# A recurrence step's gate: h's chunk 1 as one fp32 product, and the gate bias moved into the tanh

## Chip, cores and metric

One core of one Trainium2 chip. The metric is the device time of one execution in microseconds (us). Before the change the median of three runs is 439.58 us (438.99 to 439.74).

## What is computed

x has 32 batches of 256 tokens of width 256. Two residual layers follow one another. The first (an adapter MLP whose low-rank weights come from the conditioning vector) gives z = x + out for every token at once. The second walks along the tokens, one after the other:

```
Wh = W[:, :D]
Wz = W[:, D:]
leak = 1.0 - alpha

def step(h, z_t):
    gate = jax.nn.sigmoid(h @ Wh.T + z_t @ Wz.T + b)
    h_new = jnp.tanh(h * leak + gate * z_t)
    return (h_new, h_new)
...
x = x + _L1_cond_ref(cond_1024, x, L1_cond_W, L1_cond_b, L1_cond_alpha)
```

The kernel takes sigmoid(a) as (1 + tanh(a/2))/2, so that ScalarE needs the one table with tanh and gelu.

## The kernel before

Features lie on the partitions, in C = 2 chunks of 128; a token step has B = 32 columns. The 256 steps stand in NBLK = 16 blocks of TB = 16 steps; a block's 512 columns of gate sums fill one PSUM bank per chunk (`pre_gate`, two sets that alternate). Each engine has its instructions in an order written out by hand: for every step (n, s) first the recurrence's own, then `side_work(s, n)`, a piece of the MLP or of z's share of the gates for a later block.

One step goes round the engines so; t = 16n + s.

- **PE**, `step` (L430 to L451): h of step t-1 comes as two fp16 parts, `h_hi` and `h_lo` (h minus h_hi); `wh_part` holds Wh's two fp16 parts. Into each gate chunk m go h_hi of both chunks k times both weight parts (8 products, L442), then h_lo times the high part (4 products, L448). The last one of a gate chunk counts up `gate_in`.
- **ACT**, `gate_tanh` (L600 to L609): per chunk a tanh of the 32 columns, scaled by a register, which waits for `gate_in` and for `leaked`.
- **DVE**, `scan` (L741 to L751): per chunk one scan over pairs of columns that computes leak times h plus gate times z.
- **ACT**, `state_tanh` (L611 to L616): per chunk `h_hi` (fp16, L615) and then `h_all` (the same tanh in fp32, L616).
- **DVE**, a side piece, then `rest_of_h` (L757: `h_lo` for both chunks) and `leak` (L739: next step's leak times h, for both chunks, counted by `leaked`).

The gate bias stands in `pre_gate` from the start of a block: `gate_bias` (L347) multiplies a constant row of ones by the bias in three bf16 rows (`b_part`), once per chunk and block, in side work of steps 1 and 2. DVE makes those rows at the start (L856 to L863).

`early_side_work` on ACT puts a gelu between the gate tanh and the state tanh in steps 0, 14 and 15.

Of the kernel before, what the change touches and what calls it, by code (L numbers as in the profile page):

```python
# [7 lines left out]
BF16 = mybir.dt.bfloat16  # L8
F16 = mybir.dt.float16
F32R = mybir.dt.float32r  # L10
ACT = mybir.ActivationFunctionType
ALU = mybir.AluOpType
AX = mybir.AxisListType

P = 128
# [12 lines left out]
def build(nc, x, cond, small, Wt, up, down_in, w1_in, W2, b, out):  # L28
    B, D = cond.shape
    C = D // P  # L30
    R = 8
    TB = 512 // B
    NBLK = x.shape[0]
    T = NBLK * TB
    TOK = B * TB
# [7 lines left out]
    with ExitStack() as ctx:  # L43
        def sb(name, shape, dt=F32):
            return ctx.enter_context(nc.sbuf_tensor(name, shape, dt))
# [12 lines left out]
        pre, gl = ([pre_bank[c][:, i * 2 * B:(i + 1) * 2 * B].rearrange("p (b j) -> p b j", j=2) for c in range(C)]  # L58
                   for i in range(2))
# [11 lines left out]
        ones_bf = sb("ones_bf", [P, TOK], BF16)  # L71
        b_rows = sb("b_rows", [P, D])
        b_rest = sb("b_rest", [P, D])
        b_hi = sb("b_hi", [P, D], BF16)
        b_mid = sb("b_mid", [P, D], BF16)
        b_part = sb("b_part", [P, D], BF16)
# [22 lines left out]
        small_sb = sb("small_sb", [P, 4 * C + C * B + 4 * C * R])  # L99
        cols = small_sb[:, 0:4 * C].rearrange("p (i c) -> p i c", c=C)  # L100
        condT = small_sb[:, 4 * C:4 * C + C * B].rearrange("p (c b) -> p c b", c=C)
        biasT = small_sb[:, 4 * C + C * B:].rearrange("p (q c r) -> p q c r", q=4, c=C)
        leak_col = sb("leak_col", [P, C])
        cT = sb("cT", [P, C, B])
# [17 lines left out]
        s_cond_in, s_small, s_b, s_w, s_up, s_down, s_w1 = (sem(n) for n in (  # L122
            "cond_landed", "small_landed", "b_landed", "w_landed", "up_landed", "down_landed", "w1_landed"))
        s_w2 = [[sem(f"w2_landed{i}{k}") for k in range(C)] for i in range(4)]
        s_zero = sem("zeroed")
# [29 lines left out]
        gate_in, gate_out = sem("gate_in"), sem("gate_out")  # L155
        pre_made = sem("pre_made")
        hi_made, h_made, lo_made = sem("hi_made"), sem("h_made"), sem("lo_made")
        leaked = sem("leaked")
# [7 lines left out]
        def wait(eng, s, value):  # L166

            if value > 0:
                eng.wait_ge(s, value)

# [94 lines left out]
        def _(pe):  # L265
# [49 lines left out]
            def parts_product(cols, w_hi, w_lo, src_hi, src_lo, m, k, part, start=False):  # L315
                product(cols, w_lo if part == "lh" else w_hi, src_lo if part == "hl" else src_hi, m, k, start=start)
# [30 lines left out]
            def gate_bias(n, m):  # L347
                wait(pe, gate_out, 2 * TB * (n - 1))
                pe.matmul(pre_gate[n % 2][m][:, :], b_part[:, m * P:(m + 1) * P], ones_bf[:, :],  # L349
                          start=True, stop=False, skip_group_check=True)  # L350

# [7 lines left out]
            def gate_z(n, m, k, part):  # L359

                made = z_lo_made if part == "hl" else z_hi_made
                pe.wait_ge(made, 4 * (n - 1) + 2 * (2 - k))
                parts_product(pre_gate[n % 2][m][:, :], wz_hi, wz_lo, z_hi[:, k, :], z_lo[:, k, :], m, k, part)
# [6 lines left out]
            def side_work(s, n):  # L370
# [4 lines left out]
                if mid and s == 1:  # L375
                    up_base(n + 1, 1, 0, ("hh", "lh", "hl"))
                    gate_bias(n + 1, 0)
                if mid and s == 2:
                    up_base(n + 1, 1, 1, ("hh", "lh", "hl"))
                    gate_bias(n + 1, 1)  # L380
# [53 lines left out]
            def step(n, s):  # L434
                t = TB * n + s
                if t == 0:
                    return
                for k in range(C):
                    pe.wait_ge(hi_made, 2 * (t - 1) + k + 1)
                    for m in range(C):  # L440
                        for w in range(2):
                            pe.matmul(pre_gate[n % 2][m][:, s * B:(s + 1) * B],  # L442
                                      wh_part[:, w, k, m * P:(m + 1) * P], h_hi[:, k, :],
                                      start=False, stop=False, skip_group_check=True)
                for k in range(C):
                    pe.wait_ge(lo_made, 2 * (t - 1) + k + 1)
                    for m in range(C):
                        mm = pe.matmul(pre_gate[n % 2][m][:, s * B:(s + 1) * B],  # L448
                                       wh_part[:, 0, k, m * P:(m + 1) * P], h_lo[:, k, :],
                                       start=False, stop=(k == C - 1), skip_group_check=True)  # L450
                        if k == C - 1:  # L451
                            mm.then_inc(gate_in, 1)
# [95 lines left out]
            pe.wait_ge(s_parts, 2)  # L548
            for m in range(C):
                gate_bias(0, m)  # L550

            for m in range(C):
                for k in range(C):
                    pe.matmul(pre_gate[0][m][:, 0:B], wT[:, k, m * P:(m + 1) * P], condT[:, k, :],
                              start=False, stop=False, skip_group_check=True)
# [3 lines left out]
            for k in (1, 0):  # L559
                for m in range(C):  # L560
                    mm = gate_z_f32(m, k, 0, stop=(k == 0))
                    if k == 0:
                        mm.then_inc(gate_in, 1)

            pe.wait_ge(s_parts, 4)
# [7 lines left out]
        def _(act):  # L573
# [25 lines left out]
            def gate_tanh(n, s):  # L599
                for c in range(C):  # L600


                    if c == 1:
                        act.wait_ge(leaked, 2 * (TB * n + s) + c + 1)
                    act.wait_ge(gate_in, 2 * (TB * n + s) + c + 1)
                    if c == 0:
                        act.wait_ge(leaked, 2 * (TB * n + s) + c + 1)
                    act.activation(gl[c][:, :, 0], pre_gate[n % 2][c][:, s * B:(s + 1) * B],  # L608
                                   ACT.Tanh, scale=gate_scale).then_inc(gate_out, 1)  # L609

            def state_tanh(n, s):  # L611

                for c in range(C):
                    act.wait_ge(pre_made, 2 * (TB * n + s) + c + 1)
                    act.activation(h_hi[:, c, :], pre[c][:, :, 1], ACT.Tanh, scale=0.5).then_inc(hi_made, 1)  # L615
                    act.activation(h_all[:, n % 2, c, s, :], pre[c][:, :, 1], ACT.Tanh, scale=0.5).then_inc(h_made, 1)  # L616

# [26 lines left out]
            act.wait_ge(s_zero, 1)  # L644
            for i in range(3):
                nc.scalar.dma_start(b_rows[32 * i:32 * i + 1, :],
                                    b.rearrange("(a d) -> a d", a=1)).then_inc(s_b, 16)
# [51 lines left out]
        def _(dve):  # L699
# [37 lines left out]
            def leak_h(c, state, n, s):  # L737

                dve.scalar_tensor_tensor(gl[c][:, :, 1], state, leak_col[:, c:c + 1],  # L739
                                         zp[:, n % 2, c, s, :, 1], ALU.mult, ALU.add).then_inc(leaked, 1)  # L740
# [12 lines left out]
            def rest_of_h(n, s):  # L753
                t = TB * n + s
                for c in range(C):
                    dve.wait_ge(h_made, 2 * t + c + 1)
                    dve.tensor_tensor(h_lo[:, c, :], h_all[:, n % 2, c, s, :], h_hi[:, c, :],  # L757
                                      ALU.subtract).then_inc(lo_made, 1)
# [34 lines left out]
            def link(ins):  # L793

                chain[0] += 1
                ins.then_inc(s_dve, 1)
                dve.wait_ge(s_dve, chain[0])

            dve.memset(b_rows[:, :], 0.0).then_inc(s_zero, 1)
# [18 lines left out]
            link(dve.memset(ones_bf[:, :], 1.0))  # L818
            link(dve.tensor_scalar(leak_col[:, :], cols[:, 3, :], -2.0, 2.0, ALU.mult, ALU.add))

# [34 lines left out]
            dve.wait_ge(s_b, 16 * 3)  # L855
            link(dve.memset(b_part[:, :], 0.0))  # L856
            link(dve.tensor_scalar(b_rows[:, :], b_rows[:, :], w_unit_col[:, 0:1], None, ALU.mult))
            link(dve.tensor_copy(b_hi[:, :], b_rows[:, :]))
            link(dve.tensor_tensor(b_rest[:, :], b_rows[:, :], b_hi[:, :], ALU.subtract))
            link(dve.tensor_copy(b_mid[:, :], b_rest[:, :]))  # L860
            link(dve.tensor_copy(b_part[0:1, :], b_hi[0:1, :]))
            link(dve.tensor_copy(b_part[32:33, :], b_mid[32:33, :]))
            dve.tensor_tensor(b_part[64:65, :], b_rest[64:65, :], b_mid[64:65, :], ALU.subtract).then_inc(s_parts, 1)  # L863
# [79 lines left out]
```

## Time and profile before

| | us |
|---|---|
| median of three runs | 439.58 |
| the profiled execution's own time | 438.86 |
| its span, first to last instruction | 437.0 |
| first scan starts / last scan starts | 45.11 / 433.43 |
| PE busy | 419.9 (96%) |
| PE weight loads busy | 292.0 (67%) |
| DVE busy | 363.5 (83%) |
| ACT busy | 263.1 (60%) |

Engines: PE is TensorE's matmuls, PEld its weight loads, DVE is VectorE, ACT is ScalarE. A share is busy time over the span. Matmuls overlap one another and their ends are modelled, so a PE that counts as busy need not be at its limit. The 2 us between the profiled execution's time and its span lie outside the program's own instructions.

### The profile page before, as it was taken

The page shows a single profiled execution, that of the slowest core. Times are in us where ns is not written, and L with a number is a line of the kernel's source. Part 1 is how long each engine was busy: PE and PEld are TensorE (multiplying, and loading weights), DVE is VectorE, ACT ScalarE, POOL GpSimd, SP SyncE. Part 2 cuts the span into 40 slices and gives each one's busy share as a digit, 9 for nine tenths or more (in the row PEclk, how much of TensorE's full clock was granted, in tenths as well). Part 3 has the DMA queues.
Part 4 walks back from the last instruction along what each step waited for, and adds up shares of the span by engine and source line. Part 5 has one row for each costly group of instructions (what it writes and reads, how often), then busy time and mean ns, then how long its engine had stood idle before and what let it go on. Part 6 is the DMA issues. An engine that isn't in the chain of part 4 may idle for free.

```text
span 437.0 us, 13552 instructions
## 1 busy us (share of the span) xinstructions
PE 419.9 (96%) x4567; PEld 292.0 (67%) x4583; DVE 363.5 (83%) x1833; ACT 263.1 (60%) x1736; POOL 27.8 (6%) x39
## 2 busy tenths in 40 slices
PE   6999999999999999999999999999999999998896
PEld 3447767667676767667776767666676767676674
DVE  3274888888888888888888888888888888888776
ACT  2023666676767666666766566666766666666543
POOL 2000001010100001010101000010101000010000
PEclk9999999999999999999999999999999999999957
DMA  7960236351624436361515436362515345160301
GB/s 285 423 287 1 97 97 99 94 96 25 135 44 111 85 99 97 99 97 45 122 32 127 70 98 98 97 99 83 97 34 130 49 109 86 50 98 2 49 3 50
DMA packets 11452, 42.66 MB, mean 98 GB/s; under 512 B 1491, under 2 KB 2166, under 8 KB 10358
## 3 DMA queue, kind: packets, MB, share of 16 engines
q0 software_dynamic: 4176, 15.21, 22.3%
q1 hardware_dynamic: 7200, 26.58, 17.6%
q8 instruction: 36, 0.59, 0.5%
q14 instruction: 34, 0.28, 0.2%
q10 hardware_dynamic: 6, 0.00, 0.0%
HBM read 18.19 MB, written 23.59 MB: 96 GB/s over the span
## 4 chain that ended last, share of the span: by engine, by line
PE 91%; DVE 3%; ACT 3%; issue 1%; DMA 1%; SPq 0%; DVEq 0%; ACTq 0%
PE mlp L299 25%; PE pre_gate L442 16%; PE pre_gate L448 13%; PE mlp L333 12%; PE pre_gate L299 11%; PE mlp L274 7%; PE mlp L368 2%; DVE pre L748 2%; ACT h_hi L615 1%; PE pre_gate L480 1%; ACT pre L608 1%; DMA xT<-in_x 1%; PE pre_gate L349 1%; PE pre L274 1%; PE pre_gate L333 0%
## 5 line engine op out<-in xcount | busy, mean ns | idle before, releaser
L748 DVE TENSOR_TENSOR_SCAN pre<-zp,pre 128x64 f32<-128x64 f32 x512 | 121.5, 283 | 43.1 <-ACT pre L608 42.9
L442 PEld LDWEIGHTS pre_gate<-h_hi,wh_part 128*128 128x128 f16 x2040 | 77.8, 97 | 81.0 <-ACT h_hi L615 76.8
L615 ACT ACTIVATE h_hi<-pre 128x32 f16<-128x32 f32 x512 | 96.1, 197 | 55.0 <-DVE pre L748 54.8
L608 ACT ACTIVATE pre<-pre_gate 128x32 f32<-128x32 f32 x512 | 73.6, 182 | 83.8 <-PE pre_gate L448 73.8
L442 PE MATMUL pre_gate<-h_hi,wh_part 128*128 128x32 f16 x2040 | 102.7, 179 | 9.7 <-ACT h_hi L615 8.5
L739 DVE SCALAR_TENSOR_TENSOR pre<-h_all,leak_col,zp 128x32 f32<-128x32 f32 x510 | 105.8, 252 | 0.0
L616 ACT ACTIVATE h_all<-pre 128x32 f32<-128x32 f32 x512 | 95.2, 193 | 0.0
L448 PE MATMUL pre_gate<-h_lo,wh_part 128*128 128x32 f16 x1020 | 85.4, 182 | 0.0
L757 DVE TENSOR_TENSOR h_lo<-h_all,h_hi 128x32 f16<-128x32 f32 x510 | 81.0, 186 | 2.7 <-ACT h_all L616 2.7
L299 PE MATMUL mlp<-xT,down 128*128 128x512 f32 x120 | 68.2, 653 | 2.4 <-DMA xT<-in_x 2.4
L448 PEld LDWEIGHTS pre_gate<-h_lo,wh_part 128*128 128x128 f16 x1020 | 55.9, 97 | 7.4
L333 PE MATMUL mlp<-v_sb,a1T 128*128 128x256 f32 x128 | 39.0, 409 | 0.0
L299 PE MATMUL pre_gate<-z_hi,wz_hi 128*128 128x512 f32 x60 | 33.6, 603 | 0.0
L333 PE MATMUL mlp<-u_sb,b2T 128*128 128x256 f32 x120 | 33.1, 399 | 0.0
L253 POOL DMA_DIRECT2D out<-z_lo x14 | 12.0, 856 | 324.4 <-DVE z_lo L733 324.4
L299 PE MATMUL pre_gate<-z_hi,wz_lo 128*128 128x512 f32 x60 | 32.4, 584 | 0.0
L711 DVE SCALAR_TENSOR_TENSOR zp<-xT,mlp 128x256 f32<-128x256 f32 x64 | 26.0, 409 | 4.5 <-PE mlp L333 4.5
L299 PE MATMUL mlp<-hid_hi,up_hi 128*128 128x512 f32 x60 | 28.9, 482 | 0.0
L589 ACT ACTIVATE z_hi<-zp 128x256 fp32r<-128x256 f32 x60 | 26.1, 434 | 1.8
L299 PE MATMUL mlp<-hid_lo,up_hi 128*128 128x512 f32 x60 | 24.8, 414 | 0.0
L733 DVE TENSOR_TENSOR z_lo<-zp,z_hi 128x256 fp32r<-128x256 f32 x60 | 24.4, 406 | 0.0
L727 DVE TENSOR_TENSOR hid_lo<-hid,hid_hi 128x256 fp32r<-128x256 f32 x60 | 24.3, 407 | 0.0
(122 smaller groups left out, 433.6 us busy)
## 6 DMA issues: line engine op xcount, KB each, us to landing
xT<-in_x SPq DMA_DIRECT2D x16, 512.0 KB, 4.1
w<-in_W SPq DMA_DIRECT2D x8, 1024.0 KB, 15.4
out<-h_all POOLq DMA_DIRECT2D x15, 512.0 KB, 5.4
out<-z_hi SPq DMA_DIRECT2D x14, 512.0 KB, 4.9
out<-z_lo POOLq DMA_DIRECT2D x14, 512.0 KB, 5.3
wT<-in_Wt SPq DMA_DIRECT2D x1, 512.0 KB, 10.6
out<-yT SPq DMA_DIRECT2D x1, 512.0 KB, 2.6
down<-in_down SPq DMA_DIRECT2D x1, 256.0 KB, 2.8
```

Source lines behind the costliest of these rows:

```text
L274: mm = pe.matmul(bnk[j * P // 2:(j + 1) * P // 2, c0 + g * P:c0 + (g + 1) * P] .rearrange("p (s b) -> p s b", s=TB), adapt[:, q, k, b0:b0 ...
L299: return pe.matmul(out_cols, weights[:, k, m * P:(m + 1) * P], src, start=start, stop=stop, skip_group_check=True)
L333: mm = pe.matmul(by_batch(bank[:, :])[:, :, g * BG:(g + 1) * BG], rows[:, g, m * P:(m + 1) * P], src[:, g, :, :, :].rearrange("p s j b -> ...
L442: pe.matmul(pre_gate[n % 2][m][:, s * B:(s + 1) * B], wh_part[:, w, k, m * P:(m + 1) * P], h_hi[:, k, :], start=False, stop=False, skip_gr ...
L448: mm = pe.matmul(pre_gate[n % 2][m][:, s * B:(s + 1) * B], wh_part[:, 0, k, m * P:(m + 1) * P], h_lo[:, k, :], start=False, stop=(k == C - ...
L589: act.activation(z_hi[:, m, half_of(half)], zp[:, n % 2, m, half * SH:(half + 1) * SH, :, 1].rearrange("p s b -> p (s b)"), ACT.Copy).then ...
L608: act.activation(gl[c][:, :, 0], pre_gate[n % 2][c][:, s * B:(s + 1) * B], ACT.Tanh, scale=gate_scale).then_inc(gate_out, 1)
L615: act.activation(h_hi[:, c, :], pre[c][:, :, 1], ACT.Tanh, scale=0.5).then_inc(hi_made, 1)
L616: act.activation(h_all[:, n % 2, c, s, :], pre[c][:, :, 1], ACT.Tanh, scale=0.5).then_inc(h_made, 1)
L739: dve.scalar_tensor_tensor(gl[c][:, :, 1], state, leak_col[:, c:c + 1], zp[:, n % 2, c, s, :, 1], ALU.mult, ALU.add).then_inc(leaked, 1)
L748: dve.tensor_tensor_scan(pre[c].rearrange("p b j -> p (b j)"), zp[:, n % 2, c, s, :, :].rearrange("p b j -> p (b j)"), gl[c].rearrange("p ...
L757: dve.tensor_tensor(h_lo[:, c, :], h_all[:, n % 2, c, s, :], h_hi[:, c, :], ALU.subtract).then_inc(lo_made, 1)
```

## The change

In the steps that `direct` names (t after 240, or t mod 16 in 2, 3, 4, 5, 7, 12, 15: 105 steps of the first 15 blocks and 15 of the last) chunk 1 of h enters gate chunk 0 as one fp32 product of `wT` and `h_all`, in the place of two products with `h_hi` and one with `h_lo`. For that ACT writes `h_all` ahead of `h_hi` in chunk 1, and the second `h_lo` waits for `h_hi`. Gate chunk 1 keeps the fp16 parts.

In all steps the bias leaves `pre_gate`: half of it (`half_b`, one column per chunk) is the tanh's bias operand, and all that made the bf16 rows goes (three small loads, the DVE chain, the products with ones). The bias now comes with `small`, two columns more. The first z product of a bank opens the accumulation in its place. One count per chunk, `gate_ready`, which PE and DVE both raise, takes the place of `gate_in` and `leaked`.

```diff
+        def direct(t):
+            return t > TB * LAST or t % TB in (2, 3, 4, 5, 7, 12, 15)
...
-            def gate_bias(n, m):
-                wait(pe, gate_out, 2 * TB * (n - 1))
-                pe.matmul(pre_gate[n % 2][m][:, :], b_part[:, m * P:(m + 1) * P], ones_bf[:, :],
-                          start=True, stop=False, skip_group_check=True)
...
+                first = part == "hh" and k == 1
+                if first:
+                    wait(pe, gate_out, 2 * TB * (n - 1))
                 pe.wait_ge(made, 4 * (n - 1) + 2 * (2 - k))
-                parts_product(pre_gate[n % 2][m][:, :], wz_hi, wz_lo, z_hi[:, k, :], z_lo[:, k, :], m, k, part)
+                parts_product(pre_gate[n % 2][m][:, :], wz_hi, wz_lo, z_hi[:, k, :], z_lo[:, k, :], m, k, part,
+                              start=first)
...
                     up_base(n + 1, 1, 0, ("hh", "lh", "hl"))
-                    gate_bias(n + 1, 0)
                 if mid and s == 2:
                     up_base(n + 1, 1, 1, ("hh", "lh", "hl"))
-                    gate_bias(n + 1, 1)
...
+                before, last = ((t - 1) // TB) % 2, (t - 1) % TB
+                def gate_h(m, weights, h, stop=False):
+                    return pe.matmul(pre_gate[n % 2][m][:, s * B:(s + 1) * B], weights[:, m * P:(m + 1) * P], h,
+                                     start=False, stop=stop, skip_group_check=True)
+                if not direct(t):
...
+                    return
+                pe.wait_ge(hi_made, 2 * (t - 1) + 1)
+                for m in range(C):
+                    for w in range(2):
+                        gate_h(m, wh_part[:, w, 0, :], h_hi[:, 0, :])
+                pe.wait_ge(h_made, 2 * t)
+                gate_h(0, wT[:, 1, :], h_all[:, before, 1, last, :])
+                pe.wait_ge(lo_made, 2 * (t - 1) + 1)
+                gate_h(0, wh_part[:, 0, 0, :], h_lo[:, 0, :], stop=True).then_inc(gate_ready[0], 1)
+                gate_h(1, wh_part[:, 0, 0, :], h_lo[:, 0, :])
+                pe.wait_ge(hi_made, 2 * t)
+                for w in range(2):
+                    gate_h(1, wh_part[:, w, 1, :], h_hi[:, 1, :])
+                pe.wait_ge(lo_made, 2 * t)
+                gate_h(1, wh_part[:, 0, 1, :], h_lo[:, 1, :], stop=True).then_inc(gate_ready[1], 1)
...
-                    if c == 1:
-                        act.wait_ge(leaked, 2 * (TB * n + s) + c + 1)
-                    act.wait_ge(gate_in, 2 * (TB * n + s) + c + 1)
-                    if c == 0:
-                        act.wait_ge(leaked, 2 * (TB * n + s) + c + 1)
+                    act.wait_ge(gate_ready[c], 2 * (TB * n + s + 1))
                     act.activation(gl[c][:, :, 0], pre_gate[n % 2][c][:, s * B:(s + 1) * B],
-                                   ACT.Tanh, scale=gate_scale).then_inc(gate_out, 1)
+                                   ACT.Tanh, bias=half_b[:, c:c + 1], scale=gate_scale).then_inc(gate_out, 1)
...
-                    act.activation(h_hi[:, c, :], pre[c][:, :, 1], ACT.Tanh, scale=0.5).then_inc(hi_made, 1)
+                    whole_first = c == 1 and direct(TB * n + s + 1)
+                    if not whole_first:
+                        act.activation(h_hi[:, c, :], pre[c][:, :, 1], ACT.Tanh, scale=0.5).then_inc(hi_made, 1)
                     act.activation(h_all[:, n % 2, c, s, :], pre[c][:, :, 1], ACT.Tanh, scale=0.5).then_inc(h_made, 1)
+                    if whole_first:
+                        act.activation(h_hi[:, c, :], pre[c][:, :, 1], ACT.Tanh, scale=0.5).then_inc(hi_made, 1)
...
-                    dve.wait_ge(h_made, 2 * t + c + 1)
+                    dve.wait_ge(hi_made if c == 1 and direct(t + 1) else h_made, 2 * t + c + 1)
...
+            link(dve.tensor_scalar(half_b[:, :], cols[:, 4, :], 0.5, None, ALU.mult))
...
-            link(dve.memset(b_part[:, :], 0.0))
-            link(dve.tensor_scalar(b_rows[:, :], b_rows[:, :], w_unit_col[:, 0:1], None, ALU.mult))
```

On PE, the products of one step's gates, before (`pre_gate` is the gate sum, `h_hi` and `h_lo` the parts of h, `wh_part` those of Wh; first four rows chunk 0 and chunk 1 of `h_hi`, then chunk 0 and chunk 1 of `h_lo`):

```order
L442 MATMUL pre_gate<-h_hi,wh_part 128x32 [waits hi_made]
L442 MATMUL pre_gate<-h_hi,wh_part 128x32 x3
L442 MATMUL pre_gate<-h_hi,wh_part 128x32 [waits hi_made]
L442 MATMUL pre_gate<-h_hi,wh_part 128x32 x3
L448 MATMUL pre_gate<-h_lo,wh_part 128x32 [waits lo_made]
L448 MATMUL pre_gate<-h_lo,wh_part 128x32
L448 MATMUL pre_gate<-h_lo,wh_part 128x32 [waits lo_made]
L448 MATMUL pre_gate<-h_lo,wh_part 128x32
```

The same place in a direct step of the changed kernel (`wT` is W itself in fp32):

```order
L439 MATMUL pre_gate<-h_hi,wh_part 128x32 [waits hi_made]
L439 MATMUL pre_gate<-h_hi,wh_part 128x32 x3
L439 MATMUL pre_gate<-h_all,wT 128x32 [waits h_made]
L439 MATMUL pre_gate<-h_lo,wh_part 128x32 [waits lo_made]
L439 MATMUL pre_gate<-h_lo,wh_part 128x32
L439 MATMUL pre_gate<-h_hi,wh_part 128x32 [waits hi_made]
L439 MATMUL pre_gate<-h_hi,wh_part 128x32
L439 MATMUL pre_gate<-h_lo,wh_part 128x32 [waits lo_made]
```

Gate chunk 0 is complete at the fourth row and no longer waits for the second `h_lo`; twelve products have become ten, one of them fp32.

On ACT, the gate tanh and the state tanh of one step, before (output `pre` is the scan's operand in L608):

```order
L608 ACTIVATE pre<-pre_gate 128x32 [waits leaked,gate_in]
L608 ACTIVATE pre<-pre_gate 128x32 [waits gate_in,leaked]
L615 ACTIVATE h_hi<-pre 128x32 [waits pre_made]
L616 ACTIVATE h_all<-pre 128x32
L615 ACTIVATE h_hi<-pre 128x32 [waits pre_made]
L616 ACTIVATE h_all<-pre 128x32
```

The same place, ahead of a direct step, in the changed kernel:

```order
L623 ACTIVATE pre<-pre_gate,half_b 128x32 [waits gate_ready0]
L623 ACTIVATE pre<-pre_gate,half_b 128x32 [waits gate_ready1]
L633 ACTIVATE h_hi<-pre 128x32 [waits pre_made]
L634 ACTIVATE h_all<-pre 128x32
L634 ACTIVATE h_all<-pre 128x32 [waits pre_made]
L636 ACTIVATE h_hi<-pre 128x32
```

Both gate tanhs read `half_b` and have one wait, and in chunk 1 `h_all` stands ahead of `h_hi`.

## Rows read from the trace of the kernel before

**Rows 1.** The page, parts 1 and 4: busy engines, and the chain that ended last by engine.

```profile
PE 419.9 (96%) x4567; PEld 292.0 (67%) x4583; DVE 363.5 (83%) x1833; ACT 263.1 (60%) x1736; POOL 27.8 (6%) x39
...
PE 91%; DVE 3%; ACT 3%; issue 1%; DMA 1%; SPq 0%; DVEq 0%; ACTq 0%
```

**Rows 2.** Timeline, block 7, steps 3 and 4: start us, us, engine, line, idle before.

```profile
220.32 0.29 ACT L608 ACTIVATE pre<-pre_gate 128x32 f32<-128x32 f32 x2 [0.51 <-PE pre_gate L448]
220.53 0.47 DVE L748 TENSOR_TENSOR_SCAN pre<-zp,pre 128x64 f32<-128x64 f32 x2 [0.17 <-ACT pre L608]
220.86 0.20 ACT L615 ACTIVATE h_hi<-pre 128x32 f16<-128x32 f32 x1 [0.26 <-DVE pre L748]
...
221.04 0.20 ACT L615 ACTIVATE h_hi<-pre 128x32 f16<-128x32 f32 x1
221.11 0.34 PEld L442 LDWEIGHTS pre_gate<-h_hi,wh_part 128*128 128x128 f16 x8 [0.68 <-ACT h_hi L615]
...
221.13 0.19 ACT L616 ACTIVATE h_all<-pre 128x32 f32<-128x32 f32 x1
221.24 0.31 DVE L757 TENSOR_TENSOR h_lo<-h_all,h_hi 128x32 f16<-128x32 f32 x2
221.47 0.41 DVE L739 SCALAR_TENSOR_TENSOR pre<-h_all,leak_col,zp 128x32 f32<-128x32 f32 x2
...
221.47 0.35 PE L448 MATMUL pre_gate<-h_lo,wh_part 128*128 128x32 f16 x4
...
221.83 0.18 ACT L608 ACTIVATE pre<-pre_gate 128x32 f32<-128x32 f32 x1 [0.51 <-PE pre_gate L448]
```

**Rows 3.** Timeline of DVE: the first and the last of 256 steps' scans.

```profile
45.11 0.28 DVE L748 TENSOR_TENSOR_SCAN pre<-zp,pre 128x64 f32<-128x64 f32 x1
...
433.43 0.47 DVE L748 TENSOR_TENSOR_SCAN pre<-zp,pre 128x64 f32<-128x64 f32 x2 [0.18 <-ACT pre L608]
```

**Rows 4.** Groups of instructions by line and shape: busy us, mean ns, idle before.

```profile
L739 DVE SCALAR_TENSOR_TENSOR pre<-h_all,leak_col,zp 128x32 f32<-128x32 f32 x510 | 105.8, 252 | 0.0
...
L615 ACT ACTIVATE h_hi<-pre 128x32 f16<-128x32 f32 x512 | 96.1, 197 | 55.0 <-DVE pre L748 54.8
L616 ACT ACTIVATE h_all<-pre 128x32 f32<-128x32 f32 x512 | 95.2, 193 | 0.0
...
L608 ACT ACTIVATE pre<-pre_gate 128x32 f32<-128x32 f32 x512 | 73.6, 182 | 83.8 <-PE pre_gate L448 73.8 <-DVE pre L739 3.6 <-issue 0.4
...
L656 ACT ACTIVATE hidT<-pre,small_sb 128x32 f32<-128x32 f32 x2 | 0.5, 284 | 5.9 <-PE pre L472 5.9
```

**Rows 5.** Timeline of ACT: two gelus with a bias column, early in the program.

```profile
12.85 0.47 ACT L656 ACTIVATE hidT<-pre,small_sb 128x32 f32<-128x32 f32 x2 [5.91 <-PE pre L472]
```

**Rows 6.** Timeline of PE: one small fp32 product, which its semaphore released.

```profile
23.62 0.38 PE L520 MATMUL pre_gate<-w_unit,ones_row 1*128 1x1 f32 x2
```

**Rows 7.** Chain that ended last, 39 to 41 us: start, us, what.

```profile
39.45 0.38 PE pre_gate L349
39.83 0.81 PE pre_gate L554 x8
```

**Rows 8.** Chain that ended last, 219 to 222 us.

```profile
219.58 0.23 PE pre_gate L349
219.81 0.23 PE pre_gate L442 x8
```

**Rows 9.** Timeline of ACT, block 7, step 14, with early side work.

```profile
237.00 0.29 ACT L608 ACTIVATE pre<-pre_gate 128x32 f32<-128x32 f32 x2 [0.23 <-PE pre_gate L448]
237.20 0.38 ACT L582 ACTIVATE hid_hi<-mlp 128x256 fp32r<-128x256 f32 x1
237.54 0.20 ACT L615 ACTIVATE h_hi<-pre 128x32 f16<-128x32 f32 x1
```

**Rows 10.** Stretches: length, PE, PEld, DVE, ACT, POOL busy, granted clock, DMA share, GB/s.

```profile
100.00:400.00 300.00, 294.64 (x3354) 206.51 (x3366) 267.10 (x1382) 199.01 (x1332) 20.42 (x24) 1.00 0.40 84
...
424.00:437.00 13.00, 8.67 (x102) 6.44 (x100) 8.80 (x45) 5.26 (x42) 0.00 (x0) 0.76 0.14 42
```

More of the change, by code:

```diff
@@ L25, with build @@
 VARIANCE = 6
-def build(nc, x, cond, small, Wt, up, down_in, w1_in, W2, b, out):
+def build(nc, x, cond, small, Wt, up, down_in, w1_in, W2, out):
     B, D = cond.shape
@@ L70, in build @@
         wz_hi, wz_lo = (sb(f"wz_{w}", [P, C, D], F32R) for w in ("hi", "lo"))
[L71 to L76, printed above, removed]
         w1 = sb("w1", [P, C, D])
@@ L98, in build @@
         stat = sb("stat", [B, 8])
[L99 to L102, printed above, removed]
+        small_sb = sb("small_sb", [P, 5 * C + C * B + 4 * C * R])
+        cols = small_sb[:, 0:5 * C].rearrange("p (i c) -> p i c", c=C)
+        condT = small_sb[:, 5 * C:5 * C + C * B].rearrange("p (c b) -> p c b", c=C)
+        biasT = small_sb[:, 5 * C + C * B:].rearrange("p (q c r) -> p q c r", q=4, c=C)
         leak_col = sb("leak_col", [P, C])
+        half_b = sb("half_b", [P, C])
         cT = sb("cT", [P, C, B])
@@ L120, in build @@
         h_lo = sb("h_lo", [P, C, B], F16)
-        s_cond_in, s_small, s_b, s_w, s_up, s_down, s_w1 = (sem(n) for n in (
-            "cond_landed", "small_landed", "b_landed", "w_landed", "up_landed", "down_landed", "w1_landed"))
+        s_cond_in, s_small, s_w, s_up, s_down, s_w1 = (sem(n) for n in (
+            "cond_landed", "small_landed", "w_landed", "up_landed", "down_landed", "w1_landed"))
         s_w2 = [[sem(f"w2_landed{i}{k}") for k in range(C)] for i in range(4)]
-        s_zero = sem("zeroed")
         s_parts = sem("weight_parts_ready")
@@ L153, in build @@
         z_hi_made, z_lo_made = sem("z_hi_made"), sem("z_lo_made")
-        gate_in, gate_out = sem("gate_in"), sem("gate_out")
+        gate_ready = [sem(f"gate_ready{c}") for c in range(C)]
+        gate_out = sem("gate_out")
         pre_made = sem("pre_made")
         hi_made, h_made, lo_made = sem("hi_made"), sem("h_made"), sem("lo_made")
-        leaked = sem("leaked")
         LAST = NBLK - 1
@@ L437, in step @@
                     return
[L438 to L452, printed above, removed]
+                before, last = ((t - 1) // TB) % 2, (t - 1) % TB
@@ new lines, in gate_h @@
+                def gate_h(m, weights, h, stop=False):
+                    return pe.matmul(pre_gate[n % 2][m][:, s * B:(s + 1) * B], weights[:, m * P:(m + 1) * P], h,
+                                     start=False, stop=stop, skip_group_check=True)
+                if not direct(t):
+                    for k in range(C):
+                        pe.wait_ge(hi_made, 2 * (t - 1) + k + 1)
+                        for m in range(C):
+                            for w in range(2):
+                                pe.matmul(pre_gate[n % 2][m][:, s * B:(s + 1) * B],
+                                          wh_part[:, w, k, m * P:(m + 1) * P], h_hi[:, k, :],
+                                          start=False, stop=False, skip_group_check=True)
+                    for k in range(C):
+                        pe.wait_ge(lo_made, 2 * (t - 1) + k + 1)
+                        for m in range(C):
+                            mm = pe.matmul(pre_gate[n % 2][m][:, s * B:(s + 1) * B],
+                                           wh_part[:, 0, k, m * P:(m + 1) * P], h_lo[:, k, :],
+                                           start=False, stop=(k == C - 1), skip_group_check=True)
+                            if k == C - 1:
+                                mm.then_inc(gate_ready[m], 1)
+                    return
@@ new lines, in step @@
+                pe.wait_ge(hi_made, 2 * (t - 1) + 1)
+                for m in range(C):
+                    for w in range(2):
[5 more added lines that the diff above has]
+                gate_h(1, wh_part[:, 0, 0, :], h_lo[:, 0, :])
@@ L454, in _ @@
+                pe.wait_ge(hi_made, 2 * t)
+                for w in range(2):
+                    gate_h(1, wh_part[:, w, 1, :], h_hi[:, 1, :])
+                pe.wait_ge(lo_made, 2 * t)
+                gate_h(1, wh_part[:, 0, 1, :], h_lo[:, 1, :], stop=True).then_inc(gate_ready[1], 1)
             pe.wait_ge(s_ident, 2)
@@ L547, in _ @@
             down_adapter(1, 1, banks=pre_gate[1])
-            pe.wait_ge(s_parts, 2)
-            for m in range(C):
-                gate_bias(0, m)
+            pe.wait_ge(s_scaled, 2)
             for m in range(C):
@@ L554, in _ @@
                     pe.matmul(pre_gate[0][m][:, 0:B], wT[:, k, m * P:(m + 1) * P], condT[:, k, :],
-                              start=False, stop=False, skip_group_check=True)
+                              start=(k == 0), stop=False, skip_group_check=True)
             pe.wait_ge(s_rows, 2)
@@ L562, in _ @@
                     if k == 0:
-                        mm.then_inc(gate_in, 1)
-            pe.wait_ge(s_parts, 4)
+                        mm.then_inc(gate_ready[m], 1)
+            pe.wait_ge(s_parts, 3)
             for n in range(NBLK):
@@ L642, in side_work @@
                     gelu_hi(n + 2, 1, 0)
[L644 to L647, printed above, removed]
             act.wait_ge(s_dve, VARIANCE)
@@ L739, in leak_h @@
                 dve.scalar_tensor_tensor(gl[c][:, :, 1], state, leak_col[:, c:c + 1],
-                                         zp[:, n % 2, c, s, :, 1], ALU.mult, ALU.add).then_inc(leaked, 1)
+                                         zp[:, n % 2, c, s, :, 1], ALU.mult, ALU.add).then_inc(gate_ready[c], 1)
             def scan(n, s):
@@ L797, in link @@
                 dve.wait_ge(s_dve, chain[0])
-            dve.memset(b_rows[:, :], 0.0).then_inc(s_zero, 1)
             dve.wait_ge(s_cond_in, 16)
@@ L816, in _ @@
             last.then_inc(s_cond, 1)
-            link(dve.memset(ones_bf[:, :], 1.0))
             link(dve.tensor_scalar(leak_col[:, :], cols[:, 3, :], -2.0, 2.0, ALU.mult, ALU.add))
+            link(dve.tensor_scalar(half_b[:, :], cols[:, 4, :], 0.5, None, ALU.mult))
             def add_bias2(i, bnk):
@@ L854, in _ @@
                               w_unit_col[:, 0:1], None, ALU.mult).then_inc(s_scaled, 1)
-            dve.wait_ge(s_b, 16 * 3)
-            link(dve.memset(b_part[:, :], 0.0))
-            link(dve.tensor_scalar(b_rows[:, :], b_rows[:, :], w_unit_col[:, 0:1], None, ALU.mult))
[L858 to L863, printed above, removed]
             dve.wait_ge(mid_made, 2)
@@ L915 @@
     small = [v.reshape(C, P).T for v in (a["L0_cond_ln_gamma"], a["L0_cond_ln_beta"], a["L0_cond_bias1"],
-                                         a["L1_cond_alpha"])]
+                                         a["L1_cond_alpha"], a["L1_cond_b"])]
     small.append(by_partition(a["cond_1024"].T))
@@ L929 @@
         .reshape(4, C, P, 4 * P * R // 2),
-        "b": a["L1_cond_b"],
     }
```

## The prediction

> **What bounds the kernel now.** I read the page first. PE is busy 96% of the span and fills 91% of the chain that ended last, while its weight loads take 67% [rows 1]. Both PE figures rest on modelled ends of matmuls, so I asked the timeline of one step whether PE is late. It isn't: the weight load of the next gate products had been idle 0.68 us when `h_hi` released it [rows 2]. The 256 scans start from 45.11 to 433.43 us [rows 3], so a step takes 388.32 / 255 = 1.523 us, and this is a loop of latencies.
>
> To follow that loop [rows 2], set zero at 221.04, the start of chunk 1's first state tanh. The second one (`h_all`) starts at 0.09 and ends at 0.28; the pair of `h_lo` runs from 0.20 to 0.51, its second part behind that tanh; the two leaks run from 0.43 to 0.84, the first of them 0.25 long [rows 4], so until 0.68; the four products with `h_lo` are over at 0.78; the first gate tanh starts at 0.79. One step earlier a gate tanh at 220.32 is followed by the scans at 220.53 (0.21 later), and these by chunk 1's state tanh at 221.04 (0.51 later). 0.79 + 0.21 + 0.51 = 1.51: the loop accounts for the step, and no engine's total work does. So whatever makes the gate tanh longer, or lets it start sooner, goes into the time at full price, 256 times.
>
> **The bias operand.** The gate tanh takes 182 ns with no operand but its input. The trace has one kind of activation that reads a bias column: the two gelus of L656, same shape, from PSUM too, 284 ns, against 193 and 197 ns for the state tanhs [rows 4]. So the column costs 0.087 to 0.091 us, and I take 0.088. That L656 is a gelu and the others are tanhs may hold a few ns of it; the far lower end, nothing at all, is a rival below. The two gelus take 0.47 together [rows 5], so they start 0.19 apart where two gate tanhs start 0.11 apart (0.29 less 0.18) [rows 2]. The second gate tanh then starts at 0.19 behind the first and ends at 0.19 + 0.27 = 0.46; chunk 1's scan follows the first scan by 0.20 on DVE (0.47 less 0.27) and so starts at 0.27 + 0.03 + 0.20 = 0.50. It is just covered; the first tanh sets the price. In the 136 steps that aren't direct (step 0 with them) nothing else on the loop changes: 136 x 0.088 = **+12.0**.
>
> The Trainium skill, "ScalarE: Activation LUTs", section "What ACT_TABLE_LOAD costs", puts a [128,1] pointer operand at about 93 ns more per ACTIVATE, which speaks against this change more strongly still. With that figure in all 256 steps the sum would be 1.3 us higher; the rows here give 87 to 91.
>
> **One count for two waits.** Worth nothing: in chunk 0 `leaked` has come at 0.68 and `gate_in` is last; in chunk 1 the first tanh's own length is the limit. The register scale stays.
>
> **The direct steps.** Gate chunk 0 now needs leak 0 and the fp32 product. With `h_all` first, that tanh runs from 0 to 0.19. PE follows an ACT semaphore by 0.05 (220.86 + 0.20 to 221.11) [rows 2]. The fp32 product has two passes. The nearest row is L520, an fp32 product of two passes with 128 columns of weights, also released by its semaphore: 0.38 from start to end, with one moving column [rows 6]; for 32 I take 0.42. Ends: 0.20, at the pace of L554's eight passes in 0.81 [rows 7], and 0.58, were another 0.20 of loading to show. Then one product with `h_lo`, 0.03 (eight in 0.23) [rows 8], and 0.03 to ACT: 0.19 + 0.05 + 0.42 + 0.03 + 0.03 = 0.72 to 0.73. DVE arrives with it: the second `h_lo` now waits for `h_hi`, which ends where `h_all` ended, so the leaks don't move, and leak 0 at 0.68 plus 0.04 (scan end 221.00 to tanh 221.04) is 0.72. A faster product would gain no more: leak 0 is late next. Chunk 1's gate is complete at about 0.8, ahead of its tanh at 0.91 or later. So the tanh starts 0.065 sooner and takes 0.088 longer, +0.023 a step: 105 x 0.023 = **+2.4**.
>
> In the last block the granted clock is down (0.76 on the mean over 424 to 437, where 100 to 400 had 1.00) [rows 10]. PE's part of the path is longer there, and I credit no gain: 15 x 0.088 = **+1.3**.
>
> Behind the new wait for `h_all` on PE's queue stand chunk 1's products and the side work, but those wait for the second `h_lo` anyway. The store of `h_all` on POOL and SP's loads don't change place.
>
> **The early gelus.** In steps 14 and 15 of 14 blocks and step 0 of 14, 42 in all, a gelu stands between gate tanh and state tanh; the state tanh starts 0.04 before that gelu ends [rows 9]. Two wider gaps behind two biased tanhs push the gelu back 0.17, the scan only 0.09. An overlap of up to about 0.09 (0.28 less 0.19) [rows 4, 5] takes back 0.05; 0.03 stays: 42 x 0.03 = **+1.3**.
>
> **Start-up and bias products.** Two products with ones go from PE's chain at 39.45: **-0.4** [rows 7]. The DVE rows that made the bias, and three small loads, lay beside PE's work. The other 30 products (two in each of 15 blocks, 0.23 each [rows 8]) lie in PE's idle time: nothing. Should PE become late there, they are the cover that has gone free.
>
> **Sum:** 12.0 + 2.4 + 1.3 + 1.3 - 0.4 = +16.6. Against the profiled execution's 438.86 that is 455.5; the median of the runs is 0.7 higher, so **456** for the median.
>
> **Rivals.**
> - *The column is fetched while the tanh waits for its count.* Then the bias costs nothing, the direct steps gain 105 x 0.065 = 6.8 and the start 0.4: 439.6 - 7.2 = **432.4**, faster. For it: half_b is constant, so an engine could read it ahead. Against it: the second gelu of L656 waits for nothing and still starts 0.19 behind the first. It decides below 7.2 / 271 = 0.027 us a column (256 steps, and 15 for the gelus, which shrink with it). Chance 0.11, and 0.02 for a price close to that point.
> - *The fp32 product's second weight load lies in the open.* At 0.58 gate chunk 0 is there at 0.88, 0.09 later than before: 120 x 0.09 = 10.8, and 256 x 0.088 = 22.5, 1.3 and -0.4: **474**. Against it: L520 is released in the same way and shows 0.38. Chance 0.05.
> - *PE is the bound, as its 91% says.* Then latencies hide behind PE: 120 direct steps pay two passes (0.20) less three fp16 products (0.09), +13.2; 30 products with ones go, -6.9; start -0.4: +5.9, **445.5**. Against it: the 0.68 us of idle weight loads, and a step that the loop explains. Chance 0.05. The Trainium skill, "Perfetto Trace Analysis", section "Identifying the Most-Contended Engine", calls matmul busy time a poor measure of how near PE is to its limit and looks to weight loads instead; with its 67% [rows 1] the trace sides with it.
>
> **How the numbers follow.** The forecast has 0.77. Its own range: with 0.087 for the column, a direct step limited by leak 0 alone (+0.012) in all 120, and no slip behind the gelus, 11.8 + 1.4 - 0.4 = +12.8, 452.4; with 0.091, no gain in a direct step, a slip of 0.05 and 0.1 of slower clock in the last 15, 23.3 + 2.1 + 1.5 - 0.4 = +26.5, 466. I end the range at 464, as both mishaps at once are unlikely, and let it reach down to 445 for the PE-bound case. No case but the free column ends faster, by more than the 0.2% that a measurement of this kernel can tell from no change: faster 0.11, within 0.2% 0.02, slower 0.87.
>
> **What would show it.** Gate tanhs near 0.27 us in place of 0.182, 0.19 apart; steps of 1.60 us where not direct and about 1.54 where direct; in the latter the fp32 product near 0.42 us and the first gate tanh about 0.72 behind chunk 1's first state tanh, with leak 0 ending just ahead of it. Gate tanhs that stay under 0.21 would make the forecast wrong, and so would steps of 1.52 with longer tanhs: then something else was late.

## The result and the profile after

The changed kernel takes 451.9 us (median of 4 runs, 451.55 to 452.34), the kernel before 439.66 in the same comparison: ratio 1.028, 95% interval 1.026 to 1.030, 12.2 us slower. The forecast was 456, range 445 to 464. The profiled execution took 452.06 us with a span of 450.2; the scans start from 45.23 to 446.59 us, so a step takes 401.36 / 255 = 1.574 us where it took 1.523 [rows 3].

Groups of instructions by line and shape, as in [rows 4] (busy us, mean ns, idle before):

```profile
L623 ACT ACTIVATE pre<-pre_gate,half_b 128x32 f32<-128x32 f32 x512 | 112.2, 257 | 78.4 <-DVE pre L755 35.0 <-PE pre_gate L453 34.3 <-PE pre_gate L439 6.3
...
L439 PE MATMUL pre_gate<-h_all,wT 128*128 128x32 f32 x240 | 50.8, 295 | 0.0
```

The gate tanh has grown from 182 to 257 ns. Note who releases it: in some steps now leak 0 (DVE L755), in others PE's last product with `h_lo` (L453) as before.

Timeline of a step that isn't direct, block 7, steps 8 and 9 (start us, us):

```profile
234.59 0.20 ACT L633 ACTIVATE h_hi<-pre 128x32 f16<-128x32 f32 x1
...
235.02 0.42 DVE L755 SCALAR_TENSOR_TENSOR pre<-h_all,leak_col,zp 128x32 f32<-128x32 f32 x2
...
235.38 0.44 ACT L623 ACTIVATE pre<-pre_gate,half_b 128x32 f32<-128x32 f32 x2
235.68 0.47 DVE L764 TENSOR_TENSOR_SCAN pre<-zp,pre 128x64 f32<-128x64 f32 x2 [0.24 <-ACT pre L623]
```

From chunk 1's first state tanh (234.59) to the gate tanh it is 0.79, as before [rows 2]. From there to the scans it is 0.30, where it was 0.21. The pair of tanhs lasts 0.44 in the place of 0.29, and the scan pair keeps its 0.47: chunk 1's tanh is still covered. Such steps take 1.599 us, counted from scan to scan.

Timeline of a direct step, block 7, steps 2 and 3:

```profile
225.23 0.28 ACT L634 ACTIVATE h_all<-pre 128x32 f32<-128x32 f32 x2
...
225.51 0.31 DVE L773 TENSOR_TENSOR h_lo<-h_all,h_hi 128x32 f16<-128x32 f32 x2
...
225.56 0.41 PE L439 MATMUL pre_gate<-h_all,wT 128*128 128x32 f32 x2
225.74 0.42 DVE L755 SCALAR_TENSOR_TENSOR pre<-h_all,leak_col,zp 128x32 f32<-128x32 f32 x2
...
226.03 0.44 ACT L623 ACTIVATE pre<-pre_gate,half_b 128x32 f32<-128x32 f32 x2 [0.43 <-DVE pre L755]
226.32 0.47 DVE L764 TENSOR_TENSOR_SCAN pre<-zp,pre 128x64 f32<-128x64 f32 x2 [0.17 <-ACT pre L623]
```

The pair of `h_all` ends at 225.51, the second of them having started 0.20 earlier, at 225.31; this is zero. The fp32 product runs from 0.25 to 0.66, leak 0 ends at 225.74 + 0.25 = 225.99, 0.68 behind zero, and the gate tanh starts at 0.72. Scan to scan it is 1.519: the time gained before the tanh is spent in it.

Stretches (length, PE, PEld, DVE, ACT, POOL busy, granted clock, DMA share, GB/s), then PE in the last block:

```profile
424.00:437.00 13.00, 10.95 (x125) 8.92 (x126) 9.89 (x51) 7.47 (x51) 0.00 (x0) 0.85 0.17 34
437.00:450.00 13.00, 10.30 (x86) 8.54 (x86) 7.83 (x40) 5.42 (x36) 0.00 (x0) 0.50 0.14 42
```

```profile
442.09 0.64 PE L439 MATMUL pre_gate<-h_all,wT 128*128 128x32 f32 x2
```

and the gate tanh behind it:

```profile
442.79 0.44 ACT L623 ACTIVATE pre<-pre_gate,half_b 128x32 f32<-128x32 f32 x2 [0.66 <-PE pre_gate L439]
```

From 433.2 us on the granted clock is 0.5, that is 1.2 GHz. There the fp32 product takes 0.64 in the place of 0.41, the gate tanh waits for PE and no longer for leak 0, and the last eight steps take 1.753 each.

The sum of the profiled execution, from scan to scan: 135 steps that aren't direct, 1.599 for 1.517, +11.1; 105 direct ones, 1.519 for 1.517, +0.2; the last block's 15, +1.8; three steps of block 0 that are long on PE (1.88, 1.85, 1.78 for 1.73, 1.76, 1.70), +0.2 beyond that; less 0.3 for single late steps. That is the 13.0 by which the scans are stretched; with 0.1 before the first scan and a little behind the last it makes the 13.2 between the two profiled executions.

### The profile page after: what moved, and what is told of

The parts are those of the page before. It is cut to its first block, busy times and chain, and to the rows that moved or that the text cites. A ratio compares the mean times of both kernels' runs of the same rounds, so it can differ in the third digit from the quotient of the medians.

```text
span 450.2 us, 12768 instructions
## 1 busy us (share of the span) xinstructions
PE 430.8 (96%) x4431; PEld 299.4 (66%) x4431; DVE 360.6 (80%) x1824; ACT 295.9 (66%) x1736; POOL 27.8 (6%) x39
## 4 chain that ended last, share of the span: by engine, by line
PE 76%; DVE 11%; ACT 5%; DMA 4%; SPq 1%; issue 1%; DVEq 0%; ACTq 0%
PE mlp L299 18%; PE pre_gate L439 12%; PE mlp L333 12%; PE pre_gate L299 11%; PE pre_gate L447 8%; PE pre_gate L453 7%; PE mlp L274 7%; DVE pre L764 5%; DMA w<-in_W 4%; ACT pre L623 3%; DVE h_lo L773 2%; PE mlp L368 2%; DVE pre L755 1%; ACT h_hi L633 1%; DVE v_sb L719 1%
## 5 line engine op out<-in xcount | busy, mean ns | idle before, releaser
L623 ACT ACTIVATE pre<-pre_gate,half_b 128x32 f32<-128x32 f32 x512 | 112.2, 257 | 78.4 <-DVE pre L755 35.0
L755 DVE SCALAR_TENSOR_TENSOR pre<-h_all,leak_col,zp 128x32 f32<-128x32 f32 x510 | 106.2, 254 | 0.0
L633 ACT ACTIVATE h_hi<-pre 128x32 f16<-128x32 f32 x391 | 74.6, 198 | 40.1 <-DVE pre L764 40.1
L634 ACT ACTIVATE h_all<-pre 128x32 f32<-128x32 f32 x512 | 84.3, 194 | 0.0
L447 PEld LDWEIGHTS pre_gate<-h_hi,wh_part 128*128 128x128 f16 x1080 | 38.3, 96 | 45.8 <-ACT h_hi L633 45.1
L439 PEld LDWEIGHTS pre_gate<-h_hi,wh_part 128*128 128x128 f16 x720 | 34.8, 97 | 50.2 <-ACT h_hi L633 49.7
L439 PE MATMUL pre_gate<-h_hi,wh_part 128*128 128x32 f16 x720 | 56.2, 179 | 9.1 <-ACT h_hi L633 7.3
L447 PE MATMUL pre_gate<-h_hi,wh_part 128*128 128x32 f16 x1080 | 51.8, 179 | 1.4 <-ACT h_hi L633 1.4
L439 PE MATMUL pre_gate<-h_all,wT 128*128 128x32 f32 x240 | 50.8, 295 | 0.0
L453 PE MATMUL pre_gate<-h_lo,wh_part 128*128 128x32 f16 x540 | 46.5, 183 | 0.0
L439 PEld LDWEIGHTS pre_gate<-h_all,wT 128*128 128x128 f32 x240 | 37.3, 196 | 1.2
L439 PE MATMUL pre_gate<-h_lo,wh_part 128*128 128x32 f16 x360 | 34.0, 179 | 0.1
L453 PEld LDWEIGHTS pre_gate<-h_lo,wh_part 128*128 128x128 f16 x540 | 30.4, 97 | 3.6
L439 PEld LDWEIGHTS pre_gate<-h_lo,wh_part 128*128 128x128 f16 x360 | 30.6, 115 | 0.3
```

The source lines that it names most:

```text
L439: return pe.matmul(pre_gate[n % 2][m][:, s * B:(s + 1) * B], weights[:, m * P:(m + 1) * P], h, start=False, stop=stop, skip_group_check=True)
L447: pe.matmul(pre_gate[n % 2][m][:, s * B:(s + 1) * B], wh_part[:, w, k, m * P:(m + 1) * P], h_hi[:, k, :], start=False, stop=False, skip_gr ...
L453: mm = pe.matmul(pre_gate[n % 2][m][:, s * B:(s + 1) * B], wh_part[:, 0, k, m * P:(m + 1) * P], h_lo[:, k, :], start=False, stop=(k == C - ...
```

## The experiments

All ratios are to the kernel before, run beside it.

**e1: the bias back in the sums.** The changed kernel with its tanh as before, `b_part` and `gate_bias` restored:

```diff
-                                   ACT.Tanh, bias=half_b[:, c:c + 1], scale=gate_scale).then_inc(gate_out, 1)
+                                   ACT.Tanh, scale=gate_scale).then_inc(gate_out, 1)
```

> The changed kernel with its bias put back into the gate sums as before (bf16 rows times ones), and the tanh without a bias column; the direct steps and the one count stay. Theory (the column costs 0.080 us in each of 256 steps, a direct step saves 0.078 us at full clock): the tanh is back at 0.182 us, steps that aren't direct at 1.517 and direct ones at 1.44, 439.7 - 105 x 0.078 = 431.5, plus up to 2 us in the last block if its clock is low: 431 to 434. Rival (the direct steps gain nothing by themselves, or the one count costs): 439 to 441. Rival (PE has no room for shorter steps): direct steps near 1.48, 435 to 436.

430.92 us, ratio 0.980 (0.979 to 0.982): 21 us under the changed kernel and 8.4 under the kernel before. Direct steps take 1.437, others 1.517.

```profile
L631 ACT ACTIVATE pre<-pre_gate 128x32 f32<-128x32 f32 x512 | 77.9, 181 | 76.3 <-PE pre_gate L458 35.8 <-DVE pre L766 28.8 <-PE pre_gate L444 7.5
```

So the direct steps are worth 0.08 us each, and the column hid that. PE's room isn't endless: step 13, behind direct step 12, took 1.562, and direct steps 3 and 5 took 1.459 and 1.454. In block 7 the first products of these three start 0.36, 0.20 and 0.16 behind chunk 1's first state tanh, as PE still has side work, and in direct step 2, which isn't held up, 0.12.

**e2: a column of zeros, nothing else.** On the kernel before:

```diff
-                                   ACT.Tanh, scale=gate_scale).then_inc(gate_out, 1)
+                                   ACT.Tanh, bias=no_bias[:, c:c + 1], scale=gate_scale).then_inc(gate_out, 1)
```

> The kernel before with one edit: the gate tanh gets a column of zeros as its bias operand; bias products, waits and order stay. Theory (the operand itself costs 0.080 us and nothing hides it): gate tanh 0.262 us, every step 1.60, 439.7 + 256 x 0.080 = 460. Rival (the slower steps came from the one count or from PE's missing products with ones): 440.

459.58 us, ratio 1.046 (1.044 to 1.048). 20.3 / 256 = 0.079 us a step, with waits, order and bias products untouched: the operand alone does it.

```profile
L609 ACT ACTIVATE pre<-pre_gate,no_bias 128x32 f32<-128x32 f32 x512 | 112.7, 258 | 85.9 <-PE pre_gate L449 79.8 <-DVE pre L740 3.2
```

**e3: the one count, nothing else.** On the kernel before:

```diff
-                    if c == 1:
-                        act.wait_ge(leaked, 2 * (TB * n + s) + c + 1)
-                    act.wait_ge(gate_in, 2 * (TB * n + s) + c + 1)
-                    if c == 0:
-                        act.wait_ge(leaked, 2 * (TB * n + s) + c + 1)
+                    act.wait_ge(gate_ready[c], 2 * (TB * n + s + 1))
```

> The kernel before with one edit: one count per chunk, raised by PE and DVE, in the place of gate_in and leaked. Theory (both counts but the last to come were met already, so it is worth nothing): 439.7, within 0.2%. Rival (a wait less on ACT saves some of the 0.04 us of a wait): up to 0.03 us a step, 432. Rival (a count raised by two engines is slower): over 441.

438.48 us, ratio 0.998 (0.9965 to 0.9997): 0.8 us less, at the edge of what can be told. The steps are 1.517 as before, so nothing is saved on the loop. (The second tanh starts 0.093 behind the first, where it was 0.105, but chunk 1 doesn't set the step.) Past block 0, the profile of before has four single steps that are 0.15 to 0.22 us longer, and e3's has none; the changed kernel has the one count too, and its profile has two. So this is not shown to belong to the waits taken away.

**e4: the scale as a column, no bias.** On the kernel before:

```diff
-                                   ACT.Tanh, scale=gate_scale).then_inc(gate_out, 1)
+                                   ACT.Tanh, scale=w_half_col[:, 0:1]).then_inc(gate_out, 1)
```

> The kernel before with one edit: the gate tanh's scale comes from a column (128 by 1) in the place of the register; no bias operand. If any column operand costs the same: tanh near 0.26 us, steps 1.60, 460. If it is the bias addition that costs, or a column beside a register: tanh 0.18, 440.

459.73 us, ratio 1.047 (1.045 to 1.049), the tanh at 258 ns as in e2.

```profile
L609 ACT ACTIVATE pre<-pre_gate,w_half_col 128x32 f32<-128x32 f32 x512 | 112.6, 258 | 86.4 <-PE pre_gate L449 79.6 <-DVE pre L740 4.2
```

The same price is paid without any bias. So it goes with the 128 by 1 operand, whether that is a bias or a scale; with the scale in a register the tanh takes 182 ns [rows 4].

**e9: both columns,** scale and zeros, in the tanh of the kernel before.

> The kernel before with both operands of the gate tanh as columns: its scale from a column, and a column of zeros as its bias. If each column costs its 0.08 us: tanh 0.34, steps near 1.68, 480. If the two are read together: tanh 0.26, 460.

505.55 us in its one run, far over both expectations. The timelines of ACT and DVE say why:

```profile
220.74 0.62 ACT L610 ACTIVATE pre<-pre_gate,no_bias,w_half_col 128x32 f32<-128x32 f32 x2 [0.51 <-PE pre_gate L450]
```

```profile
221.13 0.56 DVE L750 TENSOR_TENSOR_SCAN pre<-zp,pre 128x64 f32<-128x64 f32 x2 [0.34 <-ACT pre L610]
```

Each column adds its part to the tanh (347 ns on the mean), but they also hold up the second tanh: it now starts 0.28 behind the first and ends behind what DVE's own pace would allow, so the scans are spread from 0.47 to 0.56. The step became 1.777: 0.26 more for two columns, where one had cost 0.08. The cover that the forecast called just enough with one column is gone with two.

**e7: leak 0 ahead of the second `h_lo`,** on e1, in front of direct steps:

```diff
                     dve.tensor_tensor(h_lo[:, c, :], h_all[:, n % 2, c, s, :], h_hi[:, c, :],
                                       ALU.subtract).then_inc(lo_made, 1)
+                    if c == 0 and direct(t + 1):
+                        if s == TB - 1:
+                            dve.wait_ge(z_made, 4 * (n + 2))
+                        leak_h(0, h_all[:, n % 2, 0, s, :], *((n, s + 1) if s < TB - 1 else (n + 1, 0)))
...
-                for c in range(C):
+                for c in range(1 if direct(TB * n + s + 1) else 0, C):
                     leak_h(c, h_all[:, n % 2, c, s, :], *((n, s + 1) if s < TB - 1 else (n + 1, 0)))
```

> The kernel of e1 with one edit: in front of a direct step DVE makes chunk 0's leak ahead of the second h_lo. It asks what limits gate chunk 0 of a direct step, since leak 0 (ends 0.683 behind chunk 1's first state tanh) and the last product (about 0.68) come together. If both are there at the same time: leak 0 ends near 0.57, the gate tanh still starts at 0.715, and the second h_lo, 0.15 later, makes the time the same or up to 2 us longer: 431 to 433. If leak 0 alone was the limit: the tanh starts at 0.66 to 0.70, 0.02 to 0.05 us less a direct step, 425 to 429.

440.19 us, ratio 1.000 (0.9985 to 1.0021), 9 us over e1. Block 7, steps 6 and 7:

```profile
226.13 0.28 ACT L641 ACTIVATE h_all<-pre 128x32 f32<-128x32 f32 x2
...
226.46 0.41 PE L444 MATMUL pre_gate<-h_all,wT 128*128 128x32 f32 x2
226.51 0.25 DVE L766 SCALAR_TENSOR_TENSOR pre<-h_all,leak_col,zp 128x32 f32<-128x32 f32 x1
...
226.67 0.19 DVE L784 TENSOR_TENSOR h_lo<-h_all,h_hi 128x32 f16<-128x32 f32 x1
...
226.92 0.40 ACT L631 ACTIVATE pre<-pre_gate 128x32 f32<-128x32 f32 x2 [0.42 <-PE pre_gate L444]
```

Leak 0 is over at 226.76, 0.16 before the tanh, and PE is now what the tanh waits for: it starts 0.712 behind zero in the place of 0.716. So both limits did lie together, and taking one away is worth 0.004. I had priced the rest too low: the second `h_lo` comes 0.14 later, chunk 1's gate with it, and PE's side work behind that, so steps 0, 3, 5, 6, 8 and 13 took 1.55 to 1.68. A block grew from 23.80 to 24.33, 8 us over 15 blocks, and in e7's profile the last block is at half clock besides; the expectation of 431 to 433 missed.

**e6: steps 6 and 9 direct as well,** on e1:

```diff
-            return t > TB * LAST or t % TB in (2, 3, 4, 5, 7, 12, 15)
+            return t > TB * LAST or t % TB in (2, 3, 4, 5, 6, 7, 9, 12, 15)
```

> The kernel of e1 (bias in the sums, one count) with direct steps 6 and 9 of each block as well. Theory (a direct step gains 0.078 us only where PE is free for its first products, by 0.12 to 0.18 after chunk 1's state tanh as these two are, and what it gains comes back in part where the next step's PE work is long): step 6 gains 0.05, step 9 0.08 but step 10 loses 0.045, 15 x (0.05 + 0.035) = 1.3 less than e1's 430.9: 429.6. Rival (PE is at its limit over a block, so a direct step more gives nothing): 430.9. Rival (direct where PE is later costs as much as it gives elsewhere): over 432.

430.97 us, ratio 0.980 (0.977 to 0.982), as e1. Step by step the expectation held: step 6 1.464, step 9 1.438, step 10 1.564, a block 23.71 us for 23.80, 1.3 over 14 blocks. The medians show nothing of it. The two profiles found the last block at unlike clocks: 25.44 us in e6's, where the granted clock is 0.5 from 410 us on, 23.15 in e1's.

```profile
409.98:429.50 19.52, 16.72 (x150) 14.60 (x146) 12.80 (x66) 7.58 (x61) 0.00 (x0) 0.50 0.10 29
```

That alone would be a loss of 2.3, but e1's profile has 1.1 more in the block before the last and starts its scans 1.1 later, so this pair doesn't tell where the 1.3 went.

**e5 and e10: no direct steps in the last block,** on e1 and on e6:

```diff
-            return t > TB * LAST or t % TB in (2, 3, 4, 5, 7, 12, 15)
+            return t <= TB * LAST and t % TB in (2, 3, 4, 5, 7, 12, 15)
```

> The kernel of e1 without direct steps in the last block. Theory (at the granted clock of 0.5 a direct step takes 1.67 us and a step of fp16 products 1.53, at full clock 1.44 against 1.517, and the last block falls on either clock from run to run): last block 24.3 to 24.5 us in every run, in the place of 23.1 to 25.9; median within 0.8 us of e1's 430.9, the spread of the runs smaller. Rival (the clock has no part in it): 15 x 0.078 = 1.2 us longer, 432.1.

> The kernel of e6 without direct steps in the last block, where e6's profile shows the granted clock at 0.5 and direct steps of 1.667 us. Theory: its blocks before the last stay at 23.71 us, 0.09 under e1's, and the last at 24.4 in the place of 25.4: 1.0 under e6, 429.6 to 430.2. Rival (the low clock follows from what PE does in the last block, and direct steps hold it up): as e6 or longer, 431 or more.

e5: 432.49 us, ratio 0.9835 (0.982 to 0.985). e10: 431.17, ratio 0.981 (0.9795 to 0.983). The last block took 24.47 and 24.37 us in their profiles, as expected, but both medians missed what the theory gave (e5 431.7 at most, e10 429.6 to 430.2) and came out where their rivals had them, and e5's spread (431.62 to 433.31) is little smaller than e1's (430.32 to 432.30). At low clock a direct step costs 1.67 and one of fp16 products 1.53, as e6's and e5's profiles show. Taking direct steps away can gain only in executions whose clock is down there, and e1's four all had a mean granted clock of 0.991 or more: e5's median is 1.6 over e1's, where the last block's direct steps give 1.2 at full clock (15 x 0.08). So the rivals' numbers came true without showing that the clock has no part.

**e8: e6 with four idle transposes more** after each of steps 7 and 8 of the block before the last:

```diff
-                if n == LAST or (not front and s > 8):
+                if n == LAST or (not front and s > 6):
```

> The kernel of e6 with four more idle transposes on PE after steps 7 and 8 of the block before the last, where PE had nothing or little to do and where the profile of e1 shows the granted clock at 0.5 for 3.4 us. If that idle stretch brought the low clock and with it the two long steps 10 and 11 there (0.28 and 0.68 us over): 0.9 less than e6. If not: as e6.

430.43 us, ratio 0.978 (0.975 to 0.981), not to be told from e6. The block before the last takes 23.61 in e6's profile and in e8's, where e1's has 24.71, so e6 lacked the long steps that this was to remove. In both the clock fell to half in the last block. Inconclusive.

The executions of e6 and e8 together do tell something of the clock: the four with a mean granted clock of 0.987 or more took 429.2 to 430.7 us, the four at 0.983 or less 431.2 to 432.1. The former lie about the expected 1.3 under e1's four on the mean. That was sorted afterwards, and no run set the clock.

No version is clearly ahead of e1. e1, e6, e8 and e10 lie within 0.8 us of one another, about 2% under the kernel before.

## Why the prediction was right, point by point

- **A loop of latencies, not PE.** Right: the kernel got longer by what was put on the loop, e2 by nothing else than one operand. PE counts as 96% busy after the change as before [rows 1].
- **The bias operand, +0.088 us in each step.** Right in kind, and 8% too high: 0.080 to 0.082. The first tanh takes 0.262 us and the second 0.253, 0.185 apart; forecast 0.27 and 0.19. So some 8 ns of L656's 284 aren't the column as it acts here. They may be the gelu's own, as I had left open, or come from where it writes; no run separates these. The Trainium skill, "ScalarE: Activation LUTs", section "What ACT_TABLE_LOAD costs", gives about 93 ns for each pointer operand; here the first cost 79 to 82 ns of a step (e2, the change), and in e9 the second added 89 to the mean tanh. The measured numbers decide the sum, and the rule's direction was the right warning.
- **One count worth nothing.** On the loop, yes (e3); the 0.8 us of e3 are at the edge of the measurement. In chunk 1 the first tanh's length was not the whole limit, as a wait less brought the second tanh 0.012 forward, but off the loop.
- **The direct steps, 0.065 sooner.** The place and both limits were right: fp32 product 0.41 (forecast 0.42), gate tanh at 0.72, leak 0 just ahead of it, and e7 shows that without leak 0 in the way PE lets the tanh start only 0.004 sooner. The saving was mis-sized, since rows with two decimals gave 0.79 for what is 0.796, and the middle of 0.72 to 0.73 was taken for what is 0.718: it is 0.078. With the column at 0.080 such a step is a draw (+0.002), not +0.023: 2.2 us of the 3.4 by which the sum (+16.6) is over the +13.2 between the profiled executions.
- **The last block, +1.3.** It lost 1.8, but not in the way named: seven of its steps took 1.52, and eight at 1.2 GHz took 1.753, since the fp32 product grew by 0.23 there. I had charged the column alone, so this term came out near for another reason than the one given.
- **The early gelus, +1.3.** This step failed. The state tanh started on time. The gelu moved back by 0.15 (forecast 0.17), from 0.20 behind the gate tanh [rows 9] to 0.35, but the state tanh only by the scan's own 0.08, from 0.54 to 0.62: a gelu of 0.38 starts at 243.65 and the state tanh at 243.92, an overlap of 0.11, where I had allowed 0.09. Such steps take 1.60 us (14 and 0) and 1.519 (15), as others do.

```profile
243.30 0.44 ACT L623 ACTIVATE pre<-pre_gate,half_b 128x32 f32<-128x32 f32 x2 [0.23 <-PE pre_gate L453]
243.65 0.38 ACT L602 ACTIVATE hid_hi<-mlp 128x256 fp32r<-128x256 f32 x1
243.92 0.20 ACT L633 ACTIVATE h_hi<-pre 128x32 f16<-128x32 f32 x1
```

- **Start-up, -0.4.** Not to be seen: the two products are gone from the chain, but in this execution PE waited until 27.5 us for the adapter weights, and the first scan starts 0.1 later. Over the profiles of this study it starts anywhere from 44.7 to 46.3.
- **The rivals.** The free column is ruled out by e2 and e4. The PE-bound case is ruled out by e1, whose direct steps are 0.08 shorter though by that rival's own sum PE has 0.11 more to do in each. The fp32 product with an open second load is ruled out at full clock by its 0.41.
- **The sum.** Forecast against the profiled pair: steps that aren't direct 12.0 for 11.1, direct ones 2.4 for 0.2, the last block 1.3 for 1.8, the gelus 1.3 for 0, the start -0.4 for +0.1; block 0 and the single late steps, together -0.1, stood in no term. Three terms were too high and two too low, so the sum is nearer than its terms, and that part is luck.

## What to carry to other kernels

In a loop of latencies each edit is priced by what it adds to or takes from the loop, and two edits in one change have to be priced apart: here one was worth 7.6 us (e3 to e1) and the other cost 21 (e1 to the changed kernel). An operand that looks free, a 128 by 1 column in an activation, cost 0.08 us each time, as the activation is on the loop; here a scale in a register (before against e4) and a bias added in an earlier sum (e1 against the changed kernel) were cheaper. Where two limits meet, moving one of them gains next to nothing and may cost what stood behind it, as in e7.

## What was not expected of the hardware

A second column costs more than the first, 0.18 us of a step against 0.08, as two activations in a row then no longer fit behind the next engine's pace (e9). A small fp32 product with its weight load, released by a semaphore, takes 0.41 us at full clock and 0.64 at half. The granted clock in the last block differs from execution to execution of the same kinds of step, 25.4 us against 23.1 for that block in e6 and e1, whose steps there are the same; what brings it down was not settled.
